# Feed-forward output as three fp16 products of split halves, and w1 and w2 prepared in the first strip

## The chip, the cores and the metric

The kernel runs on all 8 cores of one Trainium2 (trn2) chip, two cores to each of the four images. The metric is the device time of the slowest core in microseconds (us), lower is better. "Before" is the kernel as it stood, "after" the changed one.

## What is computed

The reference is a chain of three parts on 4 images of 128 channels and 64 x 64 positions. A batch normalization is followed by attention over 7 x 7 windows (8 heads, keys with relative positions). Its result passes a transformer block: a "quantum" attention made of cosines, a layer norm, a feed-forward part and a second layer norm. Last comes a spectral convolution over the sequence. The part that the change touches is the feed-forward:

```python
q = jnp.cos(phi) * jnp.cos(x[..., :8])        # 8 numbers per token
h = jax.nn.relu(q @ w1.T + b1)                # w1: [2048, 8], h: 2048 per token
f = h @ w2.T + b2                             # w2: [128, 2048]
x = layernorm(x + f)
```

## The kernel before

**Stages.** `prepare` loads the image, computes its statistics and lays out all weights (0 to 38 us). `strips` works through 8 strips of 8 image rows, 512 tokens each (38 to 680 us). The spectral convolution follows (from 680 us on).

**The strips are a hand-written pipeline.** Step i does the attention of strip i, the middle part (cosines, first layer norm) of strip i-1, the feed-forward of strip i-2 and the closing part (sum, second layer norm, choice, store) of strip i-3. Ten slots u = 0..9 make a step. Each engine has its own program, a function called once a step that writes its instructions in a fixed order (`pe_step` for TensorE, `act_step` for ScalarE, `dve_step` for VectorE, `pool_step` for GpSimd); semaphores tie them together. Steps 8 to 10 have no attention left, and TensorE and ScalarE go through a shorter order of their own there, the drain (`pe_drain`).

**A slot of attention.** TensorE makes 16 score products for four windows (L520). VectorE adds the mask and takes the row maximum (L834, four records a slot). ScalarE takes the exponentials (L705, four records). TensorE turns the probabilities round (L537) in two halves, ScalarE copies each half (L713), TensorE multiplies by the values (L552), and VectorE divides (L843, L844, L850).

**The feed-forward of a step.** The 2048 hidden numbers are 16 blocks f of 128. A block's hidden product is one bfloat16 matmul of K = 54 (L591, in `pe_hidden`); its relu goes on ScalarE to the float32 tile `st_h` (L747, in `act_relu`), two blocks to a slot, f = 2u and 2u+1, the first behind the slot's exponentials. `pe_output` adds block f to the accumulator `st_psF` with four float32 matmuls 128x128x128, one for each group of 128 tokens (L604, which the trace shows as eight records):

```python
pe.wait_ge(S[("relu_even", "relu_odd")[f % 2]], 8 * k + f // 2 + 1)
for r in range(NPAIR):
    mm = pe.matmul(psF[:, r * P:(r + 1) * P], h[:, f, r * P:(r + 1) * P], tok["w2T"][:, f, :], ...)
```

The tables OUT_EARLY, OUT_LATE and DRAIN_OUT say where blocks go: block 0 in slot 4, 1 and 2 in slot 5, 3 and 4 in slot 6, 5 in slot 7, 6 and 7 in slot 8; 8 to 12 between the projections at the next step's start, 13 to 15 in its slots 0 to 2. Then `dve_fin1` adds the accumulator to the kept residual (L909), and only after it may the next strip's block 0 be written.

**GpSimd** copies windows for the next strip, keeps three residual tiles (L431 through `pool_copy`, a multiplication by one), takes four roots a step (L1042, L1043) and chooses between two half results at the step's end (L1048, L1052).

**w1 and w2** are prepared in `prepare`: w1 with b1 as a ninth column is split into three bfloat16 parts on VectorE (`three_parts`), stacked, turned by TensorE (L207) and copied by ScalarE (L251); w2 is turned and copied in float32 (L248). The filters of the spectral part are worked out in steps 0 and 1, in slots of their own (class `Filters`), with `st_h` as their working space until the feed-forward first needs it.

## Time and profile before

| | us |
|---|---|
| runs of the kernel before | 994.87, 1003.59, 1007.81 |
| their median | 1003.59 |
| the profiled execution, its time | 1006.76 |
| its span, first to last instruction of the slowest core (core 7) | 1005.0 |
| spans of the eight cores | 987.6 to 1005.0 |
| mean granted TensorE clock of core 7 | 0.866 |

The span is what the rows of the trace add up to; the time lies 1.8 us above it. Times in rows are microseconds from the start of core 7's span, unless marked ns. Engines: PE is TensorE, PEld its weight loads, DVE VectorE, ACT ScalarE, POOL GpSimd, SPq and ACTq the DMA queues of SyncE and ScalarE. PEclk is the clock granted to TensorE as a share of full speed. "L604" is line 604 of the kernel before. In square brackets behind a row stands how long the engine was idle before it and what released it.

### The profile page before, as it was taken

What the parts mean: (1) busy time and instruction counts of PE and PEld (TensorE: products, weight loads), DVE (VectorE), ACT (ScalarE), POOL (GpSimd) and SP (SyncE); (2) the same over time, 40 slices, a digit from 0 to 9 for tenths busy, and PEclk for the clock granted to TensorE, in tenths of its full rate; (3) what the DMA queues carried; (4) which work ended last, traced back from release to release, by engine and by line L of the source; (5) the groups of instructions that cost most, each with busy time, mean ns of one, the idle gap of its engine ahead of it and who ended that gap; (6) DMA issues with size and microseconds to landing.
All of it is one profiled execution on the core that took longest, in us unless ns stands there. A gap on an engine that the chain in (4) does not pass through costs nothing. (4 is left out here: it accounts for less than half of the span.)

```text
span 1005.0 us, 25533 instructions; the slowest of 8 cores (987.6 to 1005.0 us)
## 1 busy us (share of the span) xinstructions
PE 831.6 (83%) x10080; PEld 675.7 (67%) x10080; DVE 642.1 (64%) x2204; ACT 565.1 (56%) x1283; POOL 373.8 (37%) x455
## 2 busy tenths in 40 slices
PE   1688978899889899898898986935989898989854
PEld 1466855656768668567686664735888888888854
DVE  4357493342555456564564475552999999999982
ACT  2254456466484784764837635303777877777740
POOL 3110030020104004022040031320799999999980
PEclk9965755759999899898997677977999999999996
DMA  6251140000000001001000000006200000000002
GB/s 150 85 133 44 43 65 6 2 11 2 1 2 23 7 3 27 2 2 27 3 17 1 2 17 0 17 22 158 80 12 9 11 9 10 10 9 10 8 13 48
DMA packets 45048, 27.62 MB, mean 27 GB/s; under 512 B 31344, under 2 KB 40704, under 8 KB 44416
## 3 DMA queue, kind: packets, MB, share of 16 engines
q1 hardware_dynamic: 41936, 25.18, 11.1%
q8 instruction: 80, 1.31, 0.6%
q10 hardware_dynamic: 2992, 0.80, 0.4%
q14 instruction: 40, 0.33, 0.1%
HBM read 19.10 MB, written 4.78 MB: 24 GB/s over the span
## 5 line engine op out<-in xcount | busy, mean ns | idle before, releaser
L1830 DVE SCALAR_TENSOR_TENSOR cm_A<-cm_ring,s_V,cm_A 128x256 f32<-128x256 f32 x336 | 160.3, 477 | 0.7
L834 DVE CUSTOM_DVE_ANT_0 st_Sm<-st_psS,k_mask 128x196 f32<-128x196 f32 x256 | 77.1, 357 | 130.0 <-PE st_psS L520 119.5
L604 PE MATMUL st_psF<-k_w2T,st_h 128*128 128x128 f32 x1024 | 154.9, 303 | 0.5 <-DVE st_late L909 0.5
L1830 DVE SCALAR_TENSOR_TENSOR cm_B<-cm_ring,s_V,cm_B 128x256 f32<-128x256 f32 x320 | 152.5, 477 | 0.0
L604 PEld LDWEIGHTS st_psF<-k_w2T,st_h 128*128 128x128 f32 x1024 | 135.1, 208 | 20.2 <-issue 18.3
L713 ACT COPY st_PT<-st_psT 98x512 f32<-98x512 f32 x128 | 74.9, 585 | 112.2 <-PE st_psT L537 112.1
L537 PE MATMUL st_psT<-k_ident,st_Pr 128*98 128x128 f32 x512 | 104.1, 339 | 28.7 <-ACT st_PT L713 25.4
L1886 POOL TENSOR_TENSOR cm_PA<-cm_PA,cm_ZA 128x512 f32<-128x512 f32 x80 | 102.0, 1275 | 47.9 <-ACT cm_ZB L1767 47.9
L1679 PE MATMUL cm_ring<-s_mhl,cm_X1hi 128*128 128x128 f16 (+1 forms) x1152 | 102.6, 218 | 14.7 <-DVE cm_B L1830 13.6
L1679 PE MATMUL cm_ring<-s_mhl,cm_X0hi 128*128 128x128 f16 (+1 forms) x1152 | 101.9, 218 | 12.0 <-DVE cm_B L1830 11.1
L537 PEld LDWEIGHTS st_psT<-k_ident,st_Pr 128*98 128x98 f32 x512 | 67.1, 155 | 64.3 <-issue 51.4
L1767 ACT ACTIVATE cm_ZA<-cm_ring,s_V 128x256 f32<-128x256 f32 x160 | 76.5, 478 | 47.5 <-PE cm_ring L1679 47.5
L1886 POOL TENSOR_TENSOR cm_PB<-cm_PB,cm_ZB 128x512 f32<-128x512 f32 x80 | 102.4, 1280 | 0.0
L1679 PEld LDWEIGHTS cm_ring<-s_mhl,cm_X1hi 128*128 128x128 f16 x1152 | 85.8, 98 | 23.5 <-DVE cm_B L1830 22.2
L1679 PEld LDWEIGHTS cm_ring<-s_mhl,cm_X0hi 128*128 128x128 f16 x1152 | 86.4, 98 | 19.5 <-DVE cm_B L1830 18.3
L1679 PE MATMUL cm_ring<-s_mhl,cm_X1lo 128*128 128x128 f16 (+1 forms) x576 | 97.8, 218 | 0.0
L705 ACT ACTIVATE st_Pr<-st_Sm,st_nmax 128x196 f32<-128x196 f32 x256 | 96.7, 451 | 1.7 <-DVE st_nmax L834 1.6
L1679 PE MATMUL cm_ring<-s_mhl,cm_X0lo 128*128 128x128 f16 (+1 forms) x576 | 97.5, 218 | 0.0
L552 PEld LDWEIGHTS st_psO<-st_V,st_PT 98*64 98x64 f32 x2048 | 81.3, 162 | 18.5 <-issue 16.3
L747 ACT ACTIVATE st_h<-st_psH 128x512 f32<-128x512 f32 x128 | 75.8, 592 | 31.2 <-PE st_psH L591 31.1
L552 PE MATMUL st_psO<-st_V,st_PT 98*64 98x17 f32 x2048 | 87.7, 230 | 0.0
L1042 POOL TENSOR_SCALAR st_vf<-st_mvf 128x4 f32<-128x4 f32 x16 | 3.8, 237 | 210.4 <-DVE st_mvf L802 210.4
(318 smaller groups left out, 1515.3 us busy)
## 6 DMA issues: line engine op xcount, KB each, us to landing
pr_x<-in_x_dram SPq DMA_DIRECT2D x4, 512.0 KB, 8.3
st_strip<-in_x_dram SPq DMA_DIRECT2D x8, 256.0 KB, 3.1
s_f<-table_f SPq DMA_DIRECT2D x1, 2048.0 KB, 11.6
st_h<-in_L_ffn_M_phi_plus_dram SPq DMA_DIRECT2D x16, 128.0 KB, 3.4
st_h<-n_L_ffn_M_phi_minus_dram SPq DMA_DIRECT2D x16, 128.0 KB, 3.6
u_dram<-st_uhl SPq DMA_DIRECT2D x64, 32.0 KB
fw_u<-u_dram SPq DMA_DIRECT2D x8, 256.0 KB, 5.0
...
```

The source lines that it names most:

```text
L537: mm = pe.transpose(psT[0:HALF, (2 * n + hf) * P:(2 * n + hf + 1) * P], Pr[u % 2][:, 2 * part + n, HALF * hf:HALF * hf + HALF], pers["iden ...
L552: mm = pe.matmul(psO[64 * q:64 * q + 64, (HC + 1) * g:(HC + 1) * (g + 1)], PT[s][:, 2 * j + hf, 64 * q:64 * q + 64], V[:, 2 * (2 * r + q) ...
L604: mm = pe.matmul(psF[:, r * P:(r + 1) * P], h[:, f, r * P:(r + 1) * P], tok["w2T"][:, f, :], start=(f == 0 and r == 0), stop=(f == FT - 1) ...
L705: ins = act.activation(Pr[s][:, j, :], Sm[s][:, j, :], ACT.Exp, scale=-1.0, bias=nmax[s][:, j:j + 1])
L713: act.copy(PT[u % 2][:, 4 * part:4 * part + 4, :].rearrange("p w c -> p (w c)"), psT[0:HALF, :])\
L747: act.activation(h[:, 2 * u + n, :], psH[:], ACT.Relu).then_inc(S[("relu_even", "relu_odd")[n]], 1)
L834: ins = v.tensor_tensor_reduce(Sm[s][:, j, :], psS[j][:, 0:KEYS], pers["mask"][:], -1.0, 3.0e38, ALU.add, ALU.min, nmax[s][:, j:j + 1])
L1042: ch.link(pool.tensor_scalar(vv[:, 0], mv[:, :, 1], 1e-5, None, ALU.add))
L1679: mm = pe.matmul(out[:, 2 * q + v, 0:EH * n], X[blk % 2][hx][:, q ^ r, v].rearrange("d j b -> d (j b)"), mhl[:, hm, r, k:k + n, :].rearran ...
L1767: ins = act.activation(t[:, i, :].rearrange("p (s e) -> p s e", s=4), term(ring[g % NRING][:], i), ACT.Copy, scale=V[:, v, r, blk, k + i:k ...
L1830: v.scalar_tensor_tensor(out=sums(s), in0=term(z, i), scalar=value, in1=so_far, op0=ALU.mult, op1=ALU.add).then_inc(d_summed, 1)
L1886: pool.tensor_tensor(s[:], s[:], z[:], ALU.add).then_inc(p_summed, 1)
```

## The change

**The output product.** The relu's result is now taken in two fp16 halves: `high` = the value rounded to fp16, `low` = the rest. w2 is held in two fp16 halves as well. `pe_output` multiplies high by high, high by low and low by high, 12 fp16 matmuls for a block where 4 float32 ones stood. To keep the halves in fp16's range, w1 and b1 are scaled row by row by 1024 over the row's absolute sum (`bound`), w2 is multiplied by the same sums and then scaled by 1024 over its largest value; one factor, `h_gain`, undoes both in the closing addition, which becomes a SCALAR_TENSOR_TENSOR.

**Who makes the halves.** ScalarE writes the full relu into a ring of three float32 buffers (in the filters' old space, so its tile is called fi_phis). VectorE casts it to `high` (`dve_high`, by the table HIGH_AT: in slot u blocks 2u-1 and 2u, behind the slot's maximum). GpSimd subtracts (`pool_low`), in the same slots; its keeps and first root stand ahead of the low halves, the other roots between them, the choice behind them. TensorE's wait of a block is now for its low half, and ScalarE's relu waits for the low half three blocks back.

**The drain.** There ScalarE writes both the high half and the full relu (two operations a block), the hidden products go round four banks of `st_psS` in place of one, and GpSimd follows an order of its own written out by hand (`pool_drain`).

**w1 and w2.** Their preparation leaves `prepare` (only w2's load stays, and SyncE waits for it there) and goes to step 0, in the new class `FeedForwardWeights`: SyncE loads w1 and b1 ahead of the filters' data, b1 element by element; `dve_first` stands ahead of VectorE's first maximum, `pe_turn` (16 transposes) between the value products and the first scores; slots 1 to 4 hold TensorE's 16 small products, ScalarE's four copies and, in slot 4, VectorE's two passes over 2048 elements that split w2.

```diff
-        h = sb("st_h", [P, FT, STOK])
+        h = sb("st_h", [P, 2, FT, STOK], F16)
+        h_full = [filters.phis[:, STOK * n:STOK * n + STOK] for n in range(NFULL)]
+        HIGH_AT = [[f for f in (2 * u - 1, 2 * u) if 0 <= f < FT] for u in range(10)]
...
+            if i == 0:
+                pe.wait_ge(S["q_copied"], 1)
+                weights.pe_turn(pe)
...
         def pe_output(pe, k, f):
-            pe.wait_ge(S[("relu_even", "relu_odd")[f % 2]], 8 * k + f // 2 + 1)
+            pe.wait_ge(S["h_lo"], FT * k + f + 1)
             for r in range(NPAIR):
-                mm = pe.matmul(psF[:, r * P:(r + 1) * P], h[:, f, r * P:(r + 1) * P], tok["w2T"][:, f, :],
-                               start=(f == 0 and r == 0), stop=(f == FT - 1), skip_group_check=True)
+                for m, (hh, hw) in enumerate(((0, 0), (0, 1), (1, 0))):
+                    mm = pe.matmul(psF[:, r * P:(r + 1) * P], h[:, hh, f, r * P:(r + 1) * P], tok["w2T"][:, hw, f, :],
+                                   start=(f == 0 and r == 0 and m == 0), stop=(f == FT - 1 and m == 2), skip_group_check=True)
...
-        def act_relu(act, k, u, n):
+        def act_relu(act, k, u, n, split=False):
             act.wait_ge(S["h_ready"], FT * k + 2 * u + n + 1)
-            wait(act, "ffn_done", FT * (k - 1) + 2 * u + n + 1)
+            f = 2 * u + n
+            wait(act, "h_lo", FT * k + f + 1 - NFULL)
...
-            act.activation(h[:, 2 * u + n, :], psH[:], ACT.Relu).then_inc(S[("relu_even", "relu_odd")[n]], 1)
+            full, bank = h_full[(FT * k + f) % NFULL], psH
+            if split:
+                bank = psS[f % 4]
+                act.wait_ge(S["h_hi"], FT * k + f)
+                act.wait_ge(S["ffn_done"], FT * (k - 1) + f + 1)
+                act.activation(h[:, 0, f, :], bank[:], ACT.Relu).then_inc(S["h_hi"], 1)
+            act.activation(full, bank[:], ACT.Relu).then_inc(S[("relu_even", "relu_odd")[n]], 1)
...
-            v.tensor_tensor(flat(y), psF[:], flat(x1b), ALU.add).then_inc(S["ffn_read"], 1)
+            v.scalar_tensor_tensor(out=flat(y), in0=psF[:], scalar=h_gain[:, 0:1], in1=flat(x1b),
+                                   op0=ALU.mult, op1=ALU.add).then_inc(S["ffn_read"], 1)
...
+        def dve_high(v, k, f):
+            v.wait_ge(S[("relu_even", "relu_odd")[f % 2]], 8 * k + f // 2 + 1)
+            wait(v, "ffn_done", FT * (k - 1) + f + 1)
...
+            v.tensor_copy(h[:, 0, f, :], h_full[(FT * k + f) % NFULL]).then_inc(S["h_hi"], 1)
...
+        def pool_low(pool, k, f, split=False):
+            pool.wait_ge(S["h_hi"], FT * k + f + 1)
...
+            pool.tensor_tensor(h[:, 1, f, :], h_full[(FT * k + f) % NFULL], h[:, 0, f, :], ALU.subtract).then_inc(S["h_lo"], 1)
...
+    def load(self, sp, w1, b1):
+        sp.dma_start(self.w1_in[:, :, 0:NQB], w1.rearrange("(k p) q -> p k q", p=P)).then_inc(self.S["w1_in"], 16)
+        sp.dma_start(self.b1_in, b1.rearrange("(k p) -> p k", p=P), allow_slow_non_contiguous=True).then_inc(self.S["w1_in"], 16)
+    def dve_first(self, v):
...
+        for n in range(4):
+            v.wait_ge(S["w2_turned"], n + 1)
+            v.tensor_tensor(self.w2h[:, 4 * n:4 * n + 4, :], self.banks[n % 2][:].rearrange("f (k e) -> f k e", e=P),
+                            self.bound[:, 4 * n:4 * n + 4].unsqueeze(2).to_broadcast([P, 4, P]), ALU.mult)\
+                .then_inc(S["w2_kept"], 1)
+        v.wait_ge(S["w2_kept"], 4)
+        v.tensor_reduce(self.mx[:, 0:1], self.w2h.rearrange("f k e -> f (k e)"), AX.X, ALU.max, apply_absolute_value=True)\
+            .then_inc(S["mx_ready"], 1)
```

**VectorE in a steady step, from the last maximum of slot 3 to the first of slot 4.** Before (line numbers of before; st_psS are the scores, st_psO the attention output, st_psF the feed-forward accumulator):

```order
L834 ISA st_nmax 128x1
L843 RECIPROCAL st_rden<-st_psO 128x8
L844 TENSOR_TENSOR st_at<-st_psO,st_rden 128x128
L850 TENSOR_TENSOR st_t<-st_at,st_xt 128x128
L909 TENSOR_TENSOR st_late<-st_psF,st_late 128x512
L809 TENSOR_SCALAR st_n<-st_arg,st_mvm,st_vm 128x128 x4
L834 ISA st_Sm,st_nmax<-st_psS,k_mask 128x196
```

The same place after (line numbers of after; L836 is the maximum, L921 the cast to the high half):

```order
L836 ISA st_nmax 128x1
L921 CAST st_h<-fi_phis 128x512 x2
L845 RECIPROCAL st_rden<-st_psO 128x8
L846 TENSOR_TENSOR st_at<-st_psO,st_rden 128x128
L852 TENSOR_TENSOR st_t<-st_at,st_xt 128x128
L911 SCALAR_TENSOR_TENSOR st_late<-st_psF,st_hgain,st_late 128x512
L811 TENSOR_SCALAR st_early<-st_early,st_mvm,st_vm 128x128 x4
L836 ISA st_Sm,st_nmax<-st_psS,k_mask 128x196
```

Two casts, of blocks 5 and 6, came in ahead of the attention output and the closing addition. In slot 4 two more, of blocks 7 and 8, stand between the maximum and L914 (now L925).

**GpSimd in a steady step, from the second root of the middle part to the step's end.** Before (st_vm, st_vf are variances whose roots are taken; L1048 and L1052 are the choice):

```order
L1042 TENSOR_SCALAR st_vm<-st_mvm 128x4
L1043 TENSOR_TENSOR st_vm<-st_vm,st_power 128x4
L1042 TENSOR_SCALAR st_vf<-st_mvf 128x4
L1043 TENSOR_TENSOR st_vf<-st_vf,st_power 128x4
L1042 TENSOR_SCALAR st_vf<-st_mvf 128x4
L1043 TENSOR_TENSOR st_vf<-st_vf,st_power 128x4
L1048 TENSOR_TENSOR st_late<-st_late,k_half 128x512
L1052 TENSOR_TENSOR st_late<-st_late 128x4x64
```

After (L1062 is the subtraction for the low half):

```order
L1067 TENSOR_SCALAR st_vm<-st_mvm 128x4
L1068 TENSOR_TENSOR st_vm<-st_vm,st_power 128x4
L1062 TENSOR_TENSOR st_h<-fi_phis,st_h 128x512 x8
L1067 TENSOR_SCALAR st_vf<-st_mvf 128x4
L1068 TENSOR_TENSOR st_vf<-st_vf,st_power 128x4
L1062 TENSOR_TENSOR st_h<-fi_phis,st_h 128x512 x5
L1067 TENSOR_SCALAR st_vf<-st_mvf 128x4
L1068 TENSOR_TENSOR st_vf<-st_vf,st_power 128x4
L1073 TENSOR_TENSOR st_late<-st_late,k_half 128x512
L1077 TENSOR_TENSOR st_late<-st_late 128x4x64
```

Thirteen subtractions stand between the roots there (three more ahead of the first row), and each root now waits behind those written ahead of it.

**VectorE at the start of step 0.** Before, from the end of `prepare`:

```order
L323 TENSOR_TENSOR k_b<-k_b,k_be 128x128
L324 COPY k_theta<-tw_th 128x128
L78 UNCONDITIONAL_BRANCH
L1120 UNCONDITIONAL_BRANCH
L1122 MEMSET st_qstack 128x216
L1124 MEMSET st_qstack 128x4x3
L834 ISA st_Sm,st_nmax<-st_psS,k_mask 128x196
```

After, the last rows ahead of the first maximum (st_early holds w1's working space, st_late the scaled w2):

```order
L312 CAST st_early<-st_early 128x144
L1319 COPY st_early<-st_early 128x16x9 x6
L1323 TENSOR_TENSOR st_late<-st_psF,st_early 128x512
L1323 TENSOR_TENSOR st_late<-st_psH,st_early 128x512
L1323 TENSOR_TENSOR st_late<-st_psF,st_early 128x512
L1323 TENSOR_TENSOR st_late<-st_psH,st_early 128x512
L1327 TENSOR_REDUCE st_early<-st_late 128x1
L836 ISA st_Sm,st_nmax<-st_psS,k_mask 128x196
```

The four products read what TensorE turned, and the reduction over 2048 elements stands directly ahead of the first maximum.

## Rows read from the trace of the kernel before

**Rows 1.** Windows by stage: us, busy us and records by engine, PEclk, DMA, GB/s

```profile
55.80:122.00 66.20, 57.97 (x637) 44.03 (x636) 41.69 (x175) 30.47 (x66) 5.67 (x12) 0.59 0.28 61
...
333.00:400.00 67.00, 60.77 (x713) 46.51 (x712) 37.77 (x166) 42.72 (x89) 13.70 (x22) 0.95 0.05 11
...
532.00:603.00 71.00, 62.41 (x609) 45.04 (x607) 38.41 (x166) 38.91 (x81) 10.32 (x13) 0.74 0.03 7
...
680.00:1005.00 325.00, 266.46 (x4240) 248.76 (x4240) 283.73 (x709) 206.10 (x508) 253.68 (x252) 0.95 0.14 30
```

**Rows 2.** Costliest groups of the page: busy us, mean ns, idle before and its releaser

```profile
L604 PE MATMUL st_psF<-k_w2T,st_h 128*128 128x128 f32 x1024 | 154.9, 303 | 0.5 <-DVE st_late L909 0.5
...
L1886 POOL TENSOR_TENSOR cm_PB<-cm_PB,cm_ZB 128x512 f32<-128x512 f32 x80 | 102.4, 1280 | 0.0
```

**Rows 3.** Timeline of slots 3 to 5 of a steady step: start, duration, operation

```profile
353.93 0.58 ACT L747 ACTIVATE st_h<-st_psH 128x512 f32<-128x512 f32 x1
...
354.20 0.68 DVE L909 TENSOR_TENSOR st_late<-st_psF,st_late 128x512 f32<-128x512 f32 x1
...
354.92 1.12 DVE L809 TENSOR_SCALAR st_n<-st_arg,st_mvm,st_vm 128x128 f32<-128x128 f32 x4
354.94 1.16 PE L604 MATMUL st_psF<-k_w2T,st_h 128*128 128x128 f32 x8
...
357.05 1.51 ACT L705 ACTIVATE st_Pr<-st_Sm,st_nmax 128x196 f32<-128x196 f32 x4
...
357.20 0.42 DVE L914 COPY st_late<-st_x 128x512 f32<-128x512 f32 x1
...
358.46 0.58 ACT L747 ACTIVATE st_h<-st_psH 128x512 f32<-128x512 f32 x1
...
360.31 0.36 DVE L834 CUSTOM_DVE_ANT_0 st_Sm<-st_psS,k_mask 128x196 f32<-128x196 f32 x1
...
361.53 1.51 ACT L705 ACTIVATE st_Pr<-st_Sm,st_nmax 128x196 f32<-128x196 f32 x4
...
367.39 0.61 PE L537 MATMUL st_psT<-k_ident,st_Pr 128*98 128x128 f32 x4 [1.40 <-ACT st_PT L713]
```

**Rows 4.** Timeline of the last drain steps, TensorE

```profile
627.02 0.39 PE L591 MATMUL st_psH<-k_qT,k_w1s 54*128 54x512 bf16 x1 [0.67 <-ACT k_qT L719]
...
628.42 0.39 PE L591 MATMUL st_psH<-k_qT,k_w1s 54*128 54x512 bf16 x1
...
650.53 10.98 PE L604 MATMUL st_psF<-k_w2T,st_h 128*128 128x128 f32 x96
```

**Rows 5.** Timeline of the convolution's fp16 products, TensorE

```profile
761.24 0.28 PE L1679 MATMUL cm_ring<-s_mhl,cm_X1hi 128*128 128x128 f16 x2
761.37 0.22 PE L1679 MATMUL cm_ring<-s_mhl,cm_X1lo 128*128 128x128 f16 x1
761.42 0.28 PE L1679 MATMUL cm_ring<-s_mhl,cm_X1hi 128*128 128x128 f16 x2
```

**Rows 6.** Timeline in the drain: GpSimd's choice and VectorE's four tiles beside it

```profile
653.07 1.04 POOL L1048 TENSOR_TENSOR st_late<-st_late,k_half 128x512 f32<-128x512 f32 x1
653.14 2.38 DVE L809 TENSOR_SCALAR st_late<-st_late,st_mvf,st_vf 128x128 f32<-128x128 f32 x4 [1.47 <-POOL st_vf L1043]
```

**Rows 7.** Timeline of the preparation's end, of step 0 and of step 1

```profile
32.49 0.19 DVE L317 COPY tw_w<-tw_ps 128x16 f32<-128x16 f32 x1
...
35.68 2.03 ACT L251 CAST k_w1s<-tw_ps 54x512 bf16<-54x512 f32 x4 [5.24 <-PE tw_ps L207]
...
57.45 0.36 DVE L834 CUSTOM_DVE_ANT_0 st_Sm<-st_psS,k_mask 128x196 f32<-128x196 f32 x1 [18.75 <-PE st_psS L520]
...
138.47 2.55 DVE L1442 TENSOR_REDUCE fi_mx<-st_h 128x1 f32<-128x2304 f32 x1
```

**Rows 8.** Timeline behind the longest idle stretch of a steady step, TensorE

```profile
337.75 0.60 PE L591 MATMUL st_psH<-k_qT,k_w1s 54*128 54x512 bf16 x1 [2.41 <-ACT st_h L747]
...
340.73 2.07 PE L604 MATMUL st_psF<-k_w2T,st_h 128*128 128x128 f32 x8
```

More of the change, by code:

```diff
@@ L102, in prepare @@
         ph = sb("pr_ph", [P, 3, NQB])
-        w1_in = sb("tw_w1", [P, FT, NQB + 1])
-        b1_in = sb("tw_b1", [FT, P])
-        rest = [sb(f"tw_rest{n}", [P, FT, NQB + 1]) for n in range(2)]
-        part = [sb(f"tw_part{n}", [P, FT, NQB + 1], BF16) for n in range(3)]
-        stack = sb("tw_stack", [P, FT, NST, NQB + 1], BF16)
-        w2_in = sb("tw_w2", [P, FT, P])
         th = sb("tw_th", [P, NQB])
@@ new lines, in pool_keep_mid, with pool_mid_root, pool_fin_root, pool_step @@
+        def pool_keep_mid(pool, k):
+            wait(pool, "sin_in", 2 * k)
+            pool.wait_ge(S["t0_ready"], 4 * (k + 1))
+            pool_copy(pool, t0m[:], t0[:]).then_inc(S["t0_kept"], 1)
+        def pool_mid_root(pool, ch, k, n):
+            pool_root(pool, ch, "mid", mvm, vm, 2 * k + n + 1)
+        def pool_fin_root(pool, ch, k, n):
+            pool_root(pool, ch, "fin", mvf, vf, 2 * k + n + 1)
+        def pool_step(pool, roots, i, mid=True, ffn=True, fin=True, more=True):
+            pool_windows(pool, i)
@@ L1067, in pool_step @@
             if mid:
-                wait(pool, "sin_in", 2 * (i - 1))
-                pool.wait_ge(S["t0_ready"], 4 * i)
-                pool_copy(pool, t0m[:], t0[:]).then_inc(S["t0_kept"], 1)
-                pool_root(pool, roots, "mid", mvm, vm, 2 * i - 1)
-                pool_root(pool, roots, "mid", mvm, vm, 2 * i)
+                pool_keep_mid(pool, i - 1)
+                pool_mid_root(pool, roots, i - 1, 0)
+            for u in range(10):
+                if ffn:
+                    for f in HIGH_AT[u]:
+                        pool_low(pool, i - 2, f)
+                if mid and u == 1:
+                    pool_mid_root(pool, roots, i - 1, 1)
+                if fin and u == 5:
+                    pool_fin_root(pool, roots, i - 3, 0)
+                if fin and u == 8:
+                    pool_fin_root(pool, roots, i - 3, 1)
@@ L1095, in _ @@
             sp_load(sp, 0)
+            weights.load(sp, w1, b1)
             filters.load(sp, *spectral)
```

240 lines of the change are left out of this document (178 added, 62 removed).

## The prediction

> **What bounds the kernel now.** I read the windows by stage first, then the costliest groups, the chain of events in one steady step, and at last the step's wait list. By stage [rows 1]: from 680 us on VectorE is busy 283.7 of 325 us in a part that the change doesn't touch, so the gain or loss is made before 680 us. There a steady step (333:400) keeps TensorE busy 60.8 of 67 us, with ScalarE at 42.7, VectorE at 37.8 and GpSimd at 13.7. The share says "TensorE bound", and the group list says that the feed-forward output is its largest part: 1024 records, 154.9 us [rows 2]. The share does not say that each microsecond taken from TensorE comes off the step. The timeline of slots 3 to 5 [rows 3] shows the loop of a slot: VectorE's masked maximum, ScalarE's exponentials, TensorE's transposes and values. The exponentials of slot 4 start at 357.05, those of slot 5 at 361.53 just behind the first maximum (360.31 + 0.36), so VectorE is already the last to arrive there. In the slot after that TensorE sits idle 1.40 us for ScalarE (367.39). So TensorE has the work, and VectorE and ScalarE share the end of some slots.
>
> **TensorE's price of the change.** A block f (8 float32 records) takes 10.98/12 = 0.915 us in the last run of 96 [rows 4]. Three fp16 products of the same 128x128 size, each with its own weight load, start 0.17 to 0.18 us after the three before (761.24, 761.42) [rows 5]: 12 of them take 4 x 0.17 = 0.68 us. So a block falls by 0.24 us at the full clock (the two rows stand in stages granted nearly the level of 2.4 GHz, 0.95 from 680 us [rows 1]), and by twice that, 0.47, where the clock is halved. Over 16 blocks a step holds 3.8 us. Were the records alone compared (1.16 a block), it would be 0.48 a block and 7.7 a step; I take the spacing, since records overlap.
>
> **What each block adds elsewhere.** VectorE gets a cast 128x512, for which the copy of that shape stands: 0.42 us [rows 3]. GpSimd gets a subtraction 128x512, 1.04 us by its TENSOR_TENSOR of that size [rows 6], and at most 1.28 us as its two-input additions take beside VectorE [rows 2]. 16 x 1.04 = 16.6 us on an engine busy 13.7 of 67 us [rows 1]: its sum is no bound in a step, its delay is. ScalarE's relu stays at 0.58 us in the steps and is doubled in the drain.
>
> **Where VectorE's casts wait.** They stand directly behind the slot's maximum, and the second of a slot, f = 2u, needs the relu that ScalarE does only after that slot's exponentials. In slot 3 this relu runs from 353.93 to 354.51 [rows 3]; VectorE now does its three attention operations ahead of the closing addition L909, which starts at 354.20. With a cast of 0.42 us behind 354.51 those three stand behind 354.95, about 1.5 us later than now, and L909 ends near 356.4 where it ended at 354.88. TensorE's first block of the new strip (354.94) reads no earlier than that, and its queue holds the second transpose, the copy of ScalarE and the exponentials of slot 4 behind it. These come at about 357.05 + 1.5 - 0.24 = 358.3. In slot 4 the relu of f = 8 follows the exponentials by 1.4 us (358.46 after 357.05) and ends 2.0 us after their start, 360.3; then the cast, and then the row of small operations from L914 (357.20) to the maximum at 360.31, 3.1 us. The first maximum of slot 5 comes out near 364.2, the exponentials with it, against 361.53: 2.6 us late. What follows (the sine table's load on ScalarE and TensorE's 1.40 us of idleness) moves along with it. Without these the step would give its 3.8 less 0.2 for slots that wait for ScalarE already, 3.6. With them 1.0 stays.
>
> **Contention.** The pass L809 over four tiles takes 1.12 us alone (354.92) and 2.38 us at 653.14, beside a GpSimd TENSOR_TENSOR at 653.07 [rows 3, 6]. GpSimd will subtract for 1.04 us just behind each cast, so in slot 4 the subtraction of f = 8 covers L914 and most of L887. I charge 0.3 us a step, from 0 (no overlap) to 1.3 (one such pass doubled) and in the worst two, 2.6. The Trainium skill, "GPSIMD Engine Reference", section "Key points", says that GpSimd shares its SBUF interfaces with VectorE and that the two contend where VectorE's instruction is in a two-port mode or has two SBUF inputs. The trace agrees so far as L809 goes (2.38 against 1.12); by that rule the charge would be at its upper end, since L914 is a copy and L887 has two inputs.
>
> So a steady step (3 to 7) gains 0.7 us, between 3.6 gained and 1.6 lost; five give **-3.5**. Step 2, which has blocks 0 to 12 and no closing part, gives 13 x 0.24 = 3.1 less 1.6 in slot 4: **-1.5**.
>
> **The start.** Preparation ends with VectorE's chain on w1 (from 32.49) and ScalarE's four copies, 35.68 to 37.71 [rows 7]. Both go; what is left is VectorE's last two small operations behind the mask (32.45): **-4.5**, with 0 if the w2 load were late. Step 0 takes the work in. VectorE waits 18.75 us there until 57.45 [rows 7], and hides the w1 chain in it. The 16 transposes stand on TensorE between the values and the first scores; 16 transposes at 0.15 us each (0.61 for four [rows 3]) are 2.4 us, and 3 with two waits for VectorE's products. The reduction over 2048 elements, by the one over 2304 in 2.55 us [rows 7] 2.3 us, stands in front of the first maximum; the scores cover 0.8 of it: +1.5. Slots 1 to 4 give TensorE 16 small products (+2, at the 0.59 that this step is granted [rows 1]) and VectorE two passes over 2048 elements ahead of slot 5's maximum (+2 of their 5, the rest beside exponentials). **+8.5**, from 4 to 13, if b1, which is now fetched element by element, lands before 47 us. The start is +4 in all, from -1 to +9.
>
> **The drain.** TensorE's 12 last blocks (650.53) take 12 x 0.24 = 2.9 us less. The pairs of hidden and output product follow each other by 1.40 us (627.02, 628.42) [rows 4]; now ScalarE's two relus, 1.2 us, set the pace: 16 of them, 3.2 less. The blocks at the half clock give 5 x 0.47 = 2.3. GpSimd, at 1.04 to 1.28 us a block plus roots and keeps, may pace instead and take all but the last blocks' gain. **-8**, from -3 to -12.
>
> **Sum.** +4 - 1.5 - 3.5 - 8 = -9 against the profiled execution's 1006.8 us (span 1005.0): 997.8. That execution was 3.2 above the median of the runs, 1003.6, so 994.6; I round to 994.
>
> **Rivals.** (a) *TensorE's work comes off whole.* VectorE's casts find cover: for it speaks that VectorE is idle nearly half of a step [rows 1]; against it the order just told. 5 x 3.6 = 18, step 2 3, drain 12, start 0: -33, so 970; 0.22.
> (b) *Nothing comes off the steps*, as contention and delay eat it: 0 to +1.6 a step, 5 x 0.8 = +4 instead of -3.5, drain -5: about 1005; 0.25.
> (c) *Slower: the clock.* After TensorE's idle 2.41 us at 337.75 the product L604 takes 2.07 us instead of 1.16: half clock for some 6 us [rows 8]. The change makes idle stretches of 1.5 to 2.6 us on TensorE in slots 3, 4 and 5 of each step and shortens its work between. If one more such stretch falls in slots 4 to 6, some 6 us of work take twice as long, of which about 4 are on the path. Step 7 (532:603), whose mean granted clock was 0.74 against 0.95, took 71 us where others take 66 [rows 1]: the same price of 5. Six steps x 5 = +30 on 994: 1024; it decides from five steps on. Two or three such steps give 1006. 0.13.
> (d) The change not doing what it says: the order of instructions has the fp16 products and the casts in place, so only their pace is open; none.
>
> **Chances.** My forecast with its own range 984 to 1002: 0.40; (a) 0.22, (b) 0.25, (c) 0.13. A measurement of this kernel tells about 2%, 20 us, from no change: faster means under 983.5, slower over 1023.7. Faster: (a) and the lower edge of mine, 0.28. Slower: half of (c) and a late b1 or w2 load, 0.10. Within: 0.62. The range reaches from (a) to the milder form of (c): 970 to 1014.
>
> **What would show it.** Right: blocks of 12 records at 0.68 us; L911 (formerly L909) about 1.5 us further behind slot 3's exponentials; exponentials of slot 5 some 5.9 us behind those of slot 4 where they were 4.5; step periods of 65.5 us; the last L911 8 us nearer to the last strip's start. Wrong: periods under 63.5 (a), over 66.5 (b); a granted clock under 0.85 in steps 3 to 6 (c); first scores of strip 0 more than 3 us later or earlier than told; fp16 blocks of 0.9 us would take the ground from all.

## The result, and the profile after

The changed kernel takes 1042.99 us (median of 4 runs, 1033.9 to 1053.53) where the kernel before takes 999.9 (4 runs): the ratio is 1.039, with a 95% interval of 1.027 to 1.052. The change makes the kernel slower by 4%. The run of 1053.53 us, in which the four cores of one die show a lower granted clock than the others (0.77 to 0.80 against some 0.83), is in the median and not in the ratio. The forecast of 994 us was wrong, and so was its range up to 1014.

The page of the profiled execution is that of core 5 (span 1038.0 us). Its busy times, in the order of the page:

```profile
PE 839.6 (81%) x10594; PEld 670.0 (65%) x10594; DVE 739.1 (71%) x2317; ACT 580.4 (56%) x1311; POOL 526.5 (51%) x583
```

The output product itself became cheaper as told, 130.7 us for 1536 records where [rows 2] has 154.9 for 1024, and the low halves are a new group on GpSimd:

```profile
L1062 POOL TENSOR_TENSOR st_h<-fi_phis,st_h 128x512 f16<-128x512 f32 x128 | 152.0, 1202 | 229.2 <-DVE st_h L921 221.3
...
L595 PE MATMUL st_psF<-k_w2T,st_h 128*128 128x128 f16 x1536 | 130.7, 250 | 7.7 <-DVE st_late L911 6.5
```

TensorE lost 24 us of work there and is busy for longer than before (831.6 us before, 839.6 now). A matmul record is long where the clock is low. The rows below and everything after them are of core 7, the core of the rows of before, with a span of 1031.3 us. Its windows, cut at the starts of the strips, have the columns of [rows 1]: length, busy us and records of TensorE, of its weight loads, of VectorE, ScalarE and GpSimd, then granted clock, DMA share and GB/s:

```profile
53.40:122.80 69.40, 59.99 (x664) 45.11 (x662) 49.05 (x185) 32.91 (x70) 5.67 (x12) 0.61 0.30 67
...
339.40:407.80 68.40, 60.11 (x762) 44.75 (x761) 48.08 (x183) 42.22 (x88) 32.86 (x38) 0.88 0.05 11
407.80:476.10 68.30, 60.00 (x762) 44.68 (x761) 48.05 (x182) 42.20 (x88) 32.87 (x38) 0.88 0.04 11
476.10:546.80 70.70, 62.83 (x762) 47.11 (x761) 48.03 (x182) 42.31 (x88) 32.86 (x38) 0.83 0.03 7
546.80:615.00 68.20, 56.62 (x663) 38.97 (x661) 47.07 (x175) 40.86 (x85) 32.05 (x32) 0.73 0.03 7
615.00:702.60 87.60, 47.16 (x476) 34.86 (x475) 62.27 (x141) 38.77 (x69) 52.60 (x53) 0.71 0.05 12
```

A steady step takes 68.3 to 70.7 us and more, against some 66.5 before. Its granted clock fell from 0.95 [rows 1] to 0.88 and less, and VectorE is busy 10.3 us more, where 16 casts of 0.43 us are 6.9. Where the 26.3 us of core 7's span came from, by the starts of the exponentials and of the convolution: 0.9 up to strip 2, 14.2 in the five strips 2 to 6, -0.9 in strip 7's slots, 10.7 between its last exponentials and the convolution (the drain, 119.4 before, 130.1 now), 1.4 behind it.

Slots 4 to 6 of the step of strip 5, the timeline that answers to [rows 3] (L698 are the exponentials, L925 and L889 were L914 and L887):

```profile
430.81 1.51 ACT L698 ACTIVATE st_Pr<-st_Sm,st_nmax 128x196 f32<-128x196 f32 x4
...
431.19 0.76 DVE L921 CAST st_h<-fi_phis 128x512 f16<-128x512 f32 x2
...
431.69 2.58 POOL L1062 TENSOR_TENSOR st_h<-fi_phis,st_h 128x512 f16<-128x512 f32 x2 [3.63 <-DVE st_h L921]
431.86 1.39 DVE L925 COPY st_late<-st_early 128x512 f32<-128x512 f32 x1
...
433.28 1.53 DVE L889 TENSOR_TENSOR st_early<-st_early,k_g 128x512 f32<-128x512 f32 x1
...
437.52 1.51 ACT L698 ACTIVATE st_Pr<-st_Sm,st_nmax 128x196 f32<-128x196 f32 x4 [2.44 <-DVE st_nmax L836]
...
438.04 0.96 PE L499 MATMUL st_psS<-st_K,st_Q 32*64 32x196 f32 x16 [1.43 <-DVE st_nmax L836]
...
440.50 1.46 PE L595 MATMUL st_psF<-k_w2T,st_h 128*128 128x128 f16 x12
...
443.38 1.06 PE L516 MATMUL st_psT<-k_ident,st_Pr 128*98 128x128 f32 x4 [1.42 <-ACT st_PT L706]
```

The two casts stand back to back behind the maxima, 0.76 us for both: they wait for nothing. While GpSimd subtracts (431.69 to 434.27), the copy takes 1.39 us instead of 0.42 and the product 1.53 instead of 0.69, 1.8 us together, and the exponentials of slot 5 come 6.71 us behind those of slot 4 (4.48 before). TensorE then idles 1.43 us where it did not, again 1.42 us where it did already, and from the first of them on its rows have the length of the half clock (16 scores in 0.96 us, 0.59 before; 12 products in 1.46, 0.84 elsewhere):

```profile
430.81:437.50 6.69, 5.64 (x109) 4.23 (x106) 6.42 (x20) 3.65 (x9) 2.58 (x2) 1.00 0.01 4
437.50:444.96 7.46, 5.50 (x39) 3.09 (x40) 6.05 (x29) 6.64 (x14) 5.58 (x6) 0.52 0.00 0
444.96:452.80 7.84, 7.84 (x92) 5.83 (x92) 3.75 (x13) 3.60 (x9) 1.95 (x3) 0.58 0.01 2
```

In the last of these windows (the exponentials of slots 6 and 7, 7.85 us apart here, 5.42 before) TensorE works without a gap at 0.58. In the drain VectorE is held longest:

```profile
612.44 5.60 POOL L1062 TENSOR_TENSOR st_h<-fi_phis,st_h 128x512 f16<-128x512 f32 x5
612.50 4.51 DVE L811 TENSOR_SCALAR st_early<-st_t0m,st_mvm,st_vm 128x128 f32<-128x128 f32 x4 [1.47 <-POOL st_vm L1068]
...
659.05 4.49 POOL L1062 TENSOR_TENSOR st_h<-fi_phis,st_h 128x512 f16<-128x512 f32 x4
659.12 4.50 DVE L811 TENSOR_SCALAR st_late<-st_late,st_mvf,st_vf 128x128 f32<-128x128 f32 x4 [6.64 <-POOL st_vf L1068]
```

Four tiles of 1.12 us together [rows 3] take 4.5, which is four subtractions of GpSimd: each of the four records lets one whole subtraction pass. In the second pair VectorE has besides waited 6.64 us for a root (1.47 before [rows 6]), which stands behind subtractions in GpSimd's queue.

The same over the whole drain, from the last exponentials to the spectral part's first product (L1498 before), first before, then after, then e1, the run below in which the subtraction is cut to 4 columns:

```profile
581.70:686.10 104.40, 68.04 (x495) 52.94 (x492) 56.26 (x186) 32.15 (x55) 24.97 (x32) 0.78 0.09 21
595.90:710.20 114.30, 62.18 (x662) 45.89 (x658) 77.17 (x187) 47.31 (x87) 64.87 (x66) 0.70 0.09 21
579.10:674.80 95.70, 60.38 (x665) 45.26 (x664) 53.63 (x187) 46.33 (x87) 31.89 (x65) 0.73 0.10 25
```

VectorE has one record more than before and is busy 20.9 us longer; with the subtraction cut it is back at 53.6. Its wait for the closing part's roots, 8.9 us before and 17.2 after, is still 15.8 in e1. So what the subtraction costs in the drain is the hold and not GpSimd's longer queue.

### The profile page after: what moved, and what is told of

It is laid out like the page before. It is cut to its first block and busy times, and to the rows that moved or that the text cites. A ratio compares the mean times of both kernels' runs of the same rounds, so it can differ in the third digit from the quotient of the medians.

```text
span 1038.0 us, 27029 instructions; the slowest of 8 cores (1023.3 to 1038.0 us)
## 1 busy us (share of the span) xinstructions
PE 839.6 (81%) x10594; PEld 670.0 (65%) x10594; DVE 739.1 (71%) x2317; ACT 580.4 (56%) x1311; POOL 526.5 (51%) x583
## 3 DMA queue, kind: packets, MB, share of 16 engines
q1 hardware_dynamic: 46064, 25.26, 10.7%
q8 instruction: 84, 1.38, 0.5%
## 5 line engine op out<-in xcount | busy, mean ns | idle before, releaser
L1062 POOL TENSOR_TENSOR st_h<-fi_phis,st_h 128x512 f16<-128x512 f32 x128 | 152.0, 1202 | 229.2 <-DVE st_h L921 221.3
L516 PE MATMUL st_psT<-k_ident,st_Pr 128*98 128x128 f32 x512 | 115.3, 367 | 29.8 <-ACT st_PT L706 29.2
L595 PE MATMUL st_psF<-k_w2T,st_h 128*128 128x128 f16 x1536 | 130.7, 250 | 7.7 <-DVE st_late L911 6.5
L595 PEld LDWEIGHTS st_psF<-k_w2T,st_h 128*128 128x128 f16 x1536 | 112.3, 115 | 32.8 <-issue 20.0
L836 DVE CUSTOM_DVE_ANT_0 st_Sm<-st_psS,k_mask 128x196 f32<-128x196 f32 x256 | 76.9, 356 | 64.2 <-PE st_psS L499 56.1
L516 PEld LDWEIGHTS st_psT<-k_ident,st_Pr 128*98 128x98 f32 x512 | 71.8, 168 | 69.8 <-issue 58.7
L698 ACT ACTIVATE st_Pr<-st_Sm,st_nmax 128x196 f32<-128x196 f32 x256 | 96.7, 451 | 10.9 <-DVE st_nmax L836 10.7
L531 PEld LDWEIGHTS st_psO<-st_V,st_PT 98*64 98x64 f32 x2048 | 89.4, 176 | 19.4 <-issue 18.0
L531 PE MATMUL st_psO<-st_V,st_PT 98*64 98x17 f32 x2048 | 95.9, 239 | 0.0
L1961 ACT ACTIVATE cm_ZB<-cm_ring,s_V 128x256 f32<-128x256 f32 x160 | 76.4, 477 | 0.0
```

The lines of the kernel that those rows point to most:

```text
L516: mm = pe.transpose(psT[0:HALF, (2 * n + hf) * P:(2 * n + hf + 1) * P], Pr[u % 2][:, 2 * part + n, HALF * hf:HALF * hf + HALF], pers["iden ...
L531: mm = pe.matmul(psO[64 * q:64 * q + 64, (HC + 1) * g:(HC + 1) * (g + 1)], PT[s][:, 2 * j + hf, 64 * q:64 * q + 64], V[:, 2 * (2 * r + q) ...
L595: mm = pe.matmul(psF[:, r * P:(r + 1) * P], h[:, hh, f, r * P:(r + 1) * P], tok["w2T"][:, hw, f, :], start=(f == 0 and r == 0 and m == 0), ...
L698: ins = act.activation(Pr[s][:, j, :], Sm[s][:, j, :], ACT.Exp, scale=-1.0, bias=nmax[s][:, j:j + 1])
L836: ins = v.tensor_tensor_reduce(Sm[s][:, j, :], psS[j][:, 0:KEYS], pers["mask"][:], -1.0, 3.0e38, ALU.add, ALU.min, nmax[s][:, j:j + 1])
L1062: pool.tensor_tensor(h[:, 1, f, :], h_full[(FT * k + f) % NFULL], h[:, 0, f, :], ALU.subtract).then_inc(S["h_lo"], 1)
```

## The theories and the experiments

**A.** A GpSimd operation with two inputs holds VectorE's copies and two-input operations until it ends, in slot 4 and in the drain. **B.** The casts on VectorE and the longer chain from relu to product cost the time. **C.** TensorE's longer idle time is followed by stretches at half clock, whose price comes on top. All ratios are against runs of the kernel before beside them, with 95% intervals:

| run | ratio | interval |
|---|---|---|
| changed kernel | 1.0393 | 1.027 to 1.0517 |
| e1 tiny low half | 0.9934 | 0.9913 to 0.9955 |
| e2 low half as a copy | 1.0027 | 1.0008 to 1.0045 |
| e3 TensorE's part alone | 0.9843 | 0.9801 to 0.9885 |
| e4 casts later | 1.0312 | 1.0279 to 1.0344 |
| e5 = e3, filled | 0.9634 | 0.9614 to 0.9655 |
| e6 changed, filled | 1.0285 | 1.0261 to 1.0309 |
| e7 drain's low halves on VectorE | 1.0292 | 1.0207 to 1.0377 |
| e8 three casts moved | 1.0147 | 1.0128 to 1.0167 |
| e9 before, with GpSimd work | 1.0203 | 1.018 to 1.0225 |
| e10 = e8, slot 6 filled | 0.9989 | 0.9972 to 1.0007 |
| e11 = e12, drain as e7 | 0.9798 | 0.9767 to 0.9829 |
| e12 = e10, slot 0 filled | 0.9816 | 0.9785 to 0.9848 |

"Filled" means products on TensorE that add zero, put where it had been idle. The four runs of the kernel before that stand beside the changed kernel are 994.87 to 1007.81 us; nearly all those beside the experiments are 1003 to 1010. Against these the changed kernel would be near 1.033, an estimate, so its distance to a run of the table may be 0.6 points smaller than it looks.

The distances of the exponentials in strip 4's step on core 7, worked out from the starts of their rows (first the four columns that matter, slot to slot, then from slot 7 to the next strip's slot 0), and the drain from the last exponentials to the convolution's first product (L1679 before), us:

```
          0-1    4-5    5-6    6-7    tail    drain
before    8.46   4.48   6.99   5.42   28.02   119.4
changed   7.14   6.71   7.44   7.88   26.62   130.1
e1        7.09   4.91   7.27   8.47   29.52   111.6
e2        6.60   5.61   7.43   8.47   26.61   117.6
e3        7.85   4.24   6.98   7.77   26.61   106.8
e4        7.85   6.32   7.50   5.33   37.32   132.9
e5        6.99   4.24   6.98   4.79   26.61   105.9
e6        7.14   6.71   6.98   7.77   26.61   129.9
e7        7.09   6.71   6.98   7.63   26.61   128.6
e8        7.86   4.63   6.99   7.76   26.61   131.4
e9        8.34   6.08   7.43   9.40   28.01   119.3
e10       7.85   4.63   6.98   4.79   26.61   128.4
e11       5.57   4.63   6.98   4.79   26.61   123.6
e12       5.58   4.63   6.98   4.79   26.61   130.5
```

**e1, the subtraction cut to 4 columns.**

```diff
-            pool.tensor_tensor(h[:, 1, f, :], h_full[...], h[:, 0, f, :], ALU.subtract).then_inc(S["h_lo"], 1)
+            pool.tensor_copy(h[:, 1, f, 0:4], h[:, 0, f, 0:4]).then_inc(S["h_lo"], 1)
-                for m, (hh, hw) in enumerate(((0, 0), (0, 1), (1, 0))):
+                for m, (hh, hw) in enumerate(((0, 0), (0, 1), (0, 0))):
```

> GpSimd's subtraction for the low half is cut to 4 columns (the low half is left out, TensorE multiplies the high half twice instead); the casts on VectorE, all waits and the 12 fp16 products stay. Theory A (VectorE is held while GpSimd reads and writes 128x512): the copy and the first product of slot 4 fall back from 1.39 and 1.53 us to 0.42 and 0.69, the exponentials of slots 4 and 5 are about 4.6 us apart (6.7 in the changed kernel, 4.5 before), the four tiles of the drain's normalizations take 1.1 us instead of 4.5, and the kernel is as fast as the kernel before or faster, 975 to 1000 us. Theory B (the casts on VectorE and the longer chain from relu to product cost the time): nothing of that changes, 1030 to 1045 us.

It measured 1001.04 us, 0.993 of the kernel before; slots 4 and 5 are 4.91 us apart, the drain takes 111.6 us. The subtraction alone is worth 4.6% of the kernel (4.0% by the estimate above). Against e3 there are 0.9% left, for the casts, the waits and the drain's second relu together. Theory B is out as the main cause. But slots 6 and 7 stay 8.47 us apart: the clock is a matter of its own.

**e2, the low half as a copy with one input.**

```diff
-            pool.tensor_tensor(h[:, 1, f, :], h_full[...], h[:, 0, f, :], ALU.subtract).then_inc(S["h_lo"], 1)
+            pool.tensor_copy(h[:, 1, f, :], h_full[(FT * k + f) % NFULL]).then_inc(S["h_lo"], 1)
```

> GpSimd writes the low half as a copy of the full value, with one input instead of two (the subtraction is left out). Theory A in the form that only two-input work of GpSimd holds VectorE: L925 and L889 near 0.42 and 0.69 us, time near that of the run with the tiny low half. Theory A in the form that any 128x512 work of GpSimd in SBUF holds it: L925 and L889 stay above 1.2 us, time 1025 to 1045 us.

It measured 1.003, and neither form of theory A came out as told. Its timeline at the same place:

```profile
426.92 1.49 POOL L1062 CAST st_h<-fi_phis 128x512 f16<-128x512 f32 x2 [4.52 <-DVE st_h L921]
427.10 0.83 DVE L925 COPY st_late<-st_early 128x512 f32<-128x512 f32 x1
427.97 0.97 DVE L889 TENSOR_TENSOR st_early<-st_early,k_g 128x512 f32<-128x512 f32 x1
```

A copy of 128x512 holds VectorE too (0.83 for 0.42, 0.97 for 0.69), for as long as it lasts; but two of them last 1.49 us, two subtractions 2.58. What counts is how long GpSimd's operation is, not that it has two inputs.

**e3, TensorE's part alone.**

```diff
-            act.activation(full, bank[:], ACT.Relu).then_inc(S[("relu_even", "relu_odd")[n]], 1)
+            act.activation(h[:, 0, f, :], bank[:], ACT.Relu).then_inc(S[("relu_even", "relu_odd")[n]], 1)
-            pe.wait_ge(S["h_lo"], FT * k + f + 1)
+            pe.wait_ge(S[("relu_even", "relu_odd")[f % 2]], 8 * k + f // 2 + 1)
...
-                for m, (hh, hw) in enumerate(((0, 0), (0, 1), (1, 0))):
+                for m, (hh, hw) in enumerate(((0, 0), (0, 1), (0, 0))):
```

The casts and the subtractions are taken out with it, and the drain has one relu a block again.

> Relu writes the fp16 high half directly on ScalarE; no cast, no subtraction, no second relu in the drain (low half left out); the 12 fp16 products, the four banks of the drain and the weights' preparation stay. This is the most that TensorE's part can give. If a steady step is bound by TensorE for its whole length, steps fall by 16 x 0.24 = 3.8 us, to 62.5, and the time is near 965 us. If ScalarE's and VectorE's parts of the slots take back most of it, steps are 64 to 66 us and the time 975 to 995 us. A clock that falls more often (mean granted clock under 0.95 in steps 3 to 6) would keep it near 1000 even so.

It measured 988.6 us, 0.984: the middle case. Slots 4 and 5 are 4.24 apart, the tail with its five blocks 26.61 (28.02 before, 0.28 a block), yet slots 6 and 7 are 7.77 apart against 5.42. Its timeline and windows show why:

```profile
432.51 0.61 PE L516 MATMUL st_psT<-k_ident,st_Pr 128*98 128x128 f32 x4 [2.10 <-ACT st_PT L706]
433.38 1.33 PE L595 MATMUL st_psF<-k_w2T,st_h 128*128 128x128 f16 x12
```

```profile
428.00:433.50 5.50, 3.40 (x49) 2.12 (x46) 4.17 (x23) 5.14 (x10) 1.26 (x2) 1.00 0.00 0
433.50:440.50 7.00, 7.00 (x79) 5.39 (x78) 1.22 (x8) 3.26 (x8) 0.00 (x0) 0.51 0.01 2
```

The wait for ScalarE that was 1.40 us [rows 3] is 2.10, since TensorE arrives with less work behind it, and 7 us at 0.51 follow. So a faster product alone lowers the clock here.

**e4, the casts behind the slot's other work** in slots 0, 4, 6 and 7 (the last three lines stand at the slot's end).

```diff
+        HIGH_LATE = (0, 4, 6, 7)
...
-                if ffn:
+                if ffn and u not in HIGH_LATE:
                     for f in HIGH_AT[u]:
                         dve_high(v, i - 2, f)
...
+                if ffn and u in HIGH_LATE:
+                    for f in HIGH_AT[u]:
+                        dve_high(v, i - 2, f)
```

> Nothing is left out; in slots 0, 4, 6 and 7 the casts stand behind VectorE's other work of the slot instead of ahead of it, so GpSimd's subtractions fall beside the next slot's maxima, which the trace of the changed kernel shows unslowed at 0.36 us. Theory A: exponentials of slots 4 and 5 at most 5 us apart, no idle of 1.4 us on TensorE there, and with it the half-clock stretch in slots 5 to 7 gone; steady steps 62 to 65 us, the drain as in the changed kernel, 1005 to 1020 us in all. Theory B: steps stay at 68 us, the time at 1040.

It measured 1037.43 us, ratio 1.031, more than A's 1005 to 1020. L925 and L889 were back at 0.42 and 0.69, and the exponentials of slots 4 and 5 still 6.32 apart, for another reason:

```profile
439.10 0.60 ACT L748 ACTIVATE fi_phis<-st_psH 128x512 f32<-128x512 f32 x1 [2.86 <-POOL st_h L1066]
```

ScalarE's relu now waits 2.86 us for the low half three blocks back: the ring has three buffers, and a late cast holds it. A longer ring was not tried. Slots 6 and 7 came to 5.33, and strip 4's tail to 37.32 instead: the half clock had moved there.

**e5, e3 with TensorE's gap filled.**

```diff
+        def pe_fill(pe, n):
+            pe.wait_ge(S["zeroed"], 1)
+            for _ in range(n):
+                pe.matmul(psF[:], zero[0:KST, :], tok["w1s"][:, 0:STOK], start=False, stop=False, skip_group_check=True)
...
+                if ffn and u == 6:
+                    pe_fill(pe, 8)
                 if att and 1 <= u <= 8:
                     pe_turn(pe, i, u - 1, 1)
```

> The run with TensorE's part alone (no cast, no subtraction, low half left out) plus 8 extra products of 512 columns with a zero weight tile, added into the accumulator ahead of slot 6's second transpose, where TensorE sat idle 2.10 us. Clock theory (the longer idle stretch there is followed by 6.8 us at half clock, which the kernel before did not have): exponentials of slots 6 and 7 go from 7.4 to 8.5 us apart back to about 4.9, steady steps to 62.5 to 63.5 us from 65 to 66.5, the time from 0.984 of the kernel before to about 0.970. Rival (the longer distance of slots 6 and 7 has another cause, such as ScalarE's table load): no change, or 1 to 2 us a step more.

It measured 970.97 us, 0.963 for e3's 0.984. Eight products that add zero in each of the steps 2 to 7 take 18 us off. Slots 6 and 7 are 4.79 apart, and the same part of the step holds the full clock:

```profile
415.00:425.00 10.00, 9.74 (x137) 6.38 (x136) 4.81 (x29) 8.42 (x18) 1.26 (x2) 1.00 0.01 2
```

With less idle time the half clock is gone and so are 3 us of slots 6 and 7: theory C is shown, and the rival for it (ScalarE's table load) is out, since the load is still there.

**e6, the changed kernel filled** (6 ahead of slot 6's scores, 6 ahead of its second transpose, by the same `pe_fill`).

> The changed kernel with nothing left out, plus 6 such zero products ahead of slot 6's scores and 6 ahead of its second transpose, where it sat idle 1.43 and 1.42 us. If the half-clock stretch of 13.7 us a step follows from these idles, exponentials of slots 5, 6 and 7 come to 7.0 and 5.4 apart (7.4 and 7.8 to 8.5), 3 us a step, and the time falls by about 15 us, to 1.02 to 1.03 of the kernel before; exponentials of slots 4 and 5 stay 6.7 apart, since VectorE is still held. If the clock is a consequence of less work and not of the gap, the stretch stays.

It measured 1.029, inside the forecast, though by the estimate above the fill is worth only some 0.5%. The stretch at half clock was 13.7 us in this kernel; here it is one of 7.1, behind the 1.24 us of idleness that are left ahead of the second transpose:

```profile
366.00:373.90 7.90, 6.27 (x59) 3.18 (x58) 6.50 (x33) 6.85 (x14) 5.35 (x6) 1.00 0.01 3
373.90:381.00 7.10, 7.10 (x77) 5.10 (x74) 3.99 (x13) 2.93 (x8) 2.34 (x3) 0.52 0.00 0
```

Slots 5 and 6 came back to 6.98, slots 6 and 7 stayed at 7.77: on this core 0.6 us of the 3 that were forecast. All eight cores have the same idle stretch of 1.24 us there, and on two of them (0 and 3) slots 6 and 7 of this step are 4.79 us apart, on the other six 7.7 to 7.8. So the same program with the same gap does keep its clock on one core and lose it on another.

**e7, the drain's low halves on VectorE** (GpSimd none there).

```diff
+                        v.tensor_tensor(h[:, 1, f, :], h_full[...], h[:, 0, f, :], ALU.subtract).then_inc(S["h_lo"], 1)
...
+            lows(0, 8)
             dve_fin1(v, i - 3)
```

> Nothing is left out; in the two drain steps VectorE makes the low halves (32 subtractions at 0.69 us) between its own operations, GpSimd none; the eight strips' steps are as in the changed kernel. Theory A: the four tiles of each drain normalization take 1.1 us (4.5 in the changed kernel, five times), the drain is 10 to 17 us shorter, the time 1.022 to 1.03 of the kernel before. If the drain is slow for its order of work and not for the held VectorE: within 3 us of the changed kernel, 1.036 to 1.042.

The ratio, 1.029, has a wide interval; the drain itself is 128.6 us, 1.5 shorter, not 10 to 17. The mechanism did what A says, and the price went elsewhere:

```profile
606.82 1.11 DVE L811 TENSOR_SCALAR st_early<-st_t0m,st_mvm,st_vm 128x128 f32<-128x128 f32 x4 [1.47 <-POOL st_vm L1085]
...
611.42 5.63 DVE L1039 TENSOR_TENSOR st_h<-fi_phis,st_h 128x512 f16<-128x512 f32 x7
612.18 0.60 ACT L746 ACTIVATE st_h<-st_psS 128x512 f16<-128x512 f32 x1 [5.50 <-DVE st_h L1039]
```

The four tiles take 1.11 us again, but seven subtractions stand in VectorE's queue where its own chain is the drain's path, and ScalarE waits 5.50 us for the first. Over the window of the drain shown above VectorE is busy 75.1 us for 219 records where the changed kernel has 77.2 for 187: what it no longer waits for GpSimd it now works itself.

**e8, three casts moved** on VectorE, nothing else: block 7 to the end of slot 3, ahead of slot 4's maxima, block 8 to the end of slot 4, block 0 behind `dve_mid3` in slot 0.

```diff
-                if ffn:
+                if ffn and u not in (0, 4):
...
+                if u == 0 and ffn:
+                    dve_high(v, i - 2, 0)
...
                     if mid:
                         dve_mid4c(v, mch, i - 1)
+                    if ffn:
+                        dve_high(v, i - 2, 7)
...
                         dve_keep_x1(v, mch, i - 1)
+                    if ffn:
+                        dve_high(v, i - 2, 8)
```

> Nothing is left out; only three casts move on VectorE: block 0 behind the products L875 of slot 0, block 7 ahead of slot 4's maxima and block 8 behind slot 4's other work. GpSimd's subtraction of block 7 then runs beside the maxima. Theory A: L925 and L889 at 0.42 and 0.69 us, exponentials of slots 4 and 5 at 4.9 to 5.2 us (6.7), and so no idle of 1.43 us before slot 6's scores; steps shorter by 2 us, or by up to 4 where the clock then holds; time 1.02 to 1.03 of the kernel before. If the ring of three buffers binds as it did with the later casts (ScalarE 2.86 us idle for a low half), 6.3 us as there.

It measured 1.015, better than the 1.02 to 1.03 forecast and 2.4% under the changed kernel (1.8% by the estimate above), for a change of order alone. Slots 4 and 5 are 4.63 apart. Slots 6 and 7 are still 7.76 apart, behind a gap that only moved:

```profile
434.52 1.06 PE L516 MATMUL st_psT<-k_ident,st_Pr 128*98 128x128 f32 x4 [2.48 <-ACT st_PT L706]
```

**e9, the kernel before with two subtractions of GpSimd in slot 4.** This is A by itself: no fp16, no casts. They write window space that is written anew before it is read.

```diff
+            if att and fin:
+                pool.wait_ge(S["x1b_kept"], i - 1)
+                for _ in range(2):
+                    roots.link(pool.tensor_tensor(..., t0g[:], t0m[:], ALU.subtract))
```

> The kernel before with one addition: in slot 4 of steps 3 to 7 GpSimd makes two subtractions 128x512 of kept residuals into window space that is rewritten later, released by the end of VectorE's copy L914; nothing waits for them but GpSimd's own next root. Theory A (a two-input operation of GpSimd holds VectorE's copies and two-input operations): L887 takes about 1.2 to 1.5 us instead of 0.69 and the small operations behind it one GpSimd operation each until the two are over, so the first maximum of slot 5 is 1 to 2 us later, the exponentials of slots 4 and 5 are 5.3 to 6.5 us apart (4.48 before), and TensorE idles there; each step is 1 to 2 us longer, or 3 to 4 if its clock falls for it, 1.005 to 1.02 of the kernel before. Rival: only the fp16 work (TensorE's and the casts) makes the slot long: L887 stays 0.69, ratio 1.000.

It measured 1.020, with slots 4 and 5 at 6.08. Its timeline:

```profile
433.50 0.69 DVE L887 TENSOR_TENSOR st_n<-st_n,k_g 128x512 f32<-128x512 f32 x1
433.55 3.17 POOL L1076 TENSOR_TENSOR st_xwin<-st_t0g,st_t0m 128x512 f32<-128x512 f32 x2 [14.35 <-DVE st_late L914]
434.23 1.15 DVE L888 TENSOR_TENSOR st_fq<-st_n,k_be 128x32 f32<-128x32 f32 x1
435.41 0.18 DVE L815 TENSOR_SCALAR st_fq<-st_fq 128x32 f32<-128x32 f32 x1
435.63 1.14 DVE L816 TENSOR_SCALAR st_fq<-st_fq 128x32 f32<-128x32 f32 x1
```

L887 had begun before GpSimd and kept its 0.69 (the forecast of 1.2 missed that). The next operation, 128x32, takes 1.15 us instead of 0.19, and a later one 1.14 instead of 0.18: a VectorE operation of this kind that starts while GpSimd works is over only when GpSimd's operation is. (The one between the two, begun 0.01 us behind the second subtraction, kept its 0.18 here and took 1.30 on core 0.) These small ones end 0.04 us behind it; the copy and the product 128x512 of the changed kernel, L925 and L889, end 0.28 and 0.54 us behind theirs. GpSimd waits as well: its first subtraction, begun under L887, takes 1.78 of the 3.17 us. Slots 6 and 7 went to 9.40 us from 5.42 in this kernel whose products are still float32 (9.05 to 9.35 on cores 0 to 2, but 6.52 on core 3), so an addition of 1.6 us in one slot costs 5.9 in the step, 72.1 us for 66.2, through the clock.

**e10, e11, e12, the parts put together.** e10 is e8 with `pe_fill(pe, 10)` ahead of slot 6's second transpose. e12 is e10 with `pe_fill(pe, 10)` ahead of slot 0's second hidden product, in steps with a closing part. e11 is e12 with the drain of e7.

> The run with three casts moved, plus 10 zero products ahead of slot 6's second transpose, where it showed 2.48 us of idle and then 17 us at half clock. Nothing is left out. Clock theory: exponentials of slots 6 and 7 about 4.9 apart (7.8 to 8.5), the tail of the step 26.6 us in every step, steady steps 64 us (66.7 to 69.9 in that run), ratio 0.99 to 1.00 (1.0147). If the stretch stays: 1.015.

> As the run before it, with 10 more zero products ahead of slot 0's second hidden product (2.7 us of idle, then 3.4 us at half clock) and the drain's low halves on VectorE. Nothing is left out. The first exponentials' distance falls from 7.1 to 6.0 us and the drain from 131 to 127 us: 0.98 to 0.99 of the kernel before. If the zero products in slot 0 only delay TensorE, 0.99 to 1.00.

> As the run with three casts moved and slot 6 filled, with the 10 zero products in slot 0, the drain's low halves on GpSimd as in the changed kernel. It tells the two additions of the run before it apart: 1 us a step shorter than without slot 0's products (5 us in all), and 3 us longer than with the drain's low halves on VectorE.

e10 measured 0.999, with slots 6 and 7 at 4.79 in each strip from 2 on and the tail at 26.61 from 3 on. e12 measured 0.982: slots 0 and 1 went from 7.85 to 5.58 us, a steady step from 63.8 to 61.5. That is more than the 1 us forecast. e11 measured 0.980, 987.28 us beside 1006.68 of the kernel before; its interval and that of e12 overlap, so the drain's arrangement isn't told apart. Both leave nothing out and are faster than both kernels. That does not show that the fp16 product pays: with it, and with slot 6 filled, e10 is level with the kernel before, and the last 1.7% come from a gap in slot 0 behind which the kernel before has half clock too [rows 8]. The kernel before with its gaps filled was not run. What remains in them is the drain: 123.6 and 130.5 us, where e3 has 106.8.

## Why the prediction was wrong

- *TensorE's price, 0.24 us a block.* Right: the tail of a step has five blocks and fell by 1.40 us, 0.28 each.
- *The casts wait for the relu behind the exponentials, and block 0's product and slot 4 are 1.5 and 2.6 us late.* Wrong. In slots 1 to 7 ScalarE does block 2u's relu between its two copies, ahead of the slot's exponentials, and only block 2u+1's behind them. So the relu at 353.93 was block 7's and not block 6's, and block 6's was long done when VectorE came to its cast. The two casts take 0.76 us and wait for nothing, and slots 3 and 4 are 4.56 apart (4.54 before). The distance of 5.9 us that I forecast for slots 4 and 5 came near the measured 6.71 by luck: the mechanism was another.
- *Contention, 0.3 us a step, 1.3 or 2.6 at worst.* This is the step on which the forecast failed. In slot 4 of strips 4 to 6 it cost 1.8 us, where 1.3 was to be the upper end and 2.6 the worst case, and in the drain, for which I charged nothing, 20.9 us of VectorE's time. The row with 2.38 us [rows 6] said that four tiles can be held twice; I counted how long the subtractions overlap with two rows of VectorE, where each operation that starts meanwhile waits until the subtraction is over. The Trainium skill, "GPSIMD Engine Reference", section "Key points", says that GpSimd shares its SBUF interfaces with VectorE, with contention where VectorE's instruction is in a two-port mode or has two SBUF inputs; it named the upper end. The trace agrees for the product L889, which has two (1.53 us for 0.69). The copy L925 is held as well (1.39 for 0.42), and in e2 a GpSimd operation with one input is enough to do it.
- *The clock, rival (c), 0.13.* This is the second. Its mechanism was the right one, with its idle stretches in slots 4 to 6, and I gave it a small chance because the idle of 1.40 us of before had no consequence. In slots 5 to 7 it costs 2.9 us in strip 4's step (5.42 to 7.88, 6.99 to 7.44), and in strip 6's, where slots 6 and 7 are 8.47 apart and the tail is 28.39, some 5.3, near the 5 that I took from step 7. e5 shows that it eats into the gain of even TensorE's part alone. The late casts that I named for it had no part in it: e9 has it with GpSimd's work alone, and e3 with the faster product alone.
- *The drain, -8.* Wrong in sign: +10.7. Without the subtraction it is 111.6 us (e1), -7.8, so the sum came out for the rest, though no run shows its terms one by one; 18.5 us are the subtraction's. I priced GpSimd's pace there and not what it does to VectorE: busy 77.2 us where it was 56.3, with one record more.
- *The start, +4.* Too high: +0.9 at strip 2. TensorE reached strip 0's patches at 53.36 instead of 55.70 us, with the 16 transposes (2.5 us) in front of them, so the preparation gave back 4.8 us, near the 4.5 forecast. The reduction takes 2.29 us as told, strip 0's exponentials come 1.1 us earlier (57.2 for 58.3), and steps 0 and 1 lose 2.0. The +8.5 came to 5.7.
- *Sum.* Core 7's span grew by 26.3 us where -9 was forecast, 35.3 apart: 18.3 in the strips (-5.0 forecast, 14.2 - 0.9 measured), 18.7 in the drain (-8, +10.7), -3.1 at the start, 1.4 in the convolution. The slowest cores of the two executions, 1038.0 and 1005.0, are 33 us apart. In strip 4's step, 2.2 us longer, the hold is 1.8, the casts 0.4 and the clock of slots 5 to 7 2.9; the tail gives back 1.4 and slots 0 to 2 1.6.
